# Attention layer in f16 halves: deeper projections and output product, one bank for values, low probabilities on GpSimd

## The diff under test

Queries and keys get a second PSUM bank, four buffers each for their halves, and are projected three units ahead. Values go from two banks to one, and their projection waits for the split of the pair before. The output product moves from two behind to three behind. In VectorE's slot the split of queries and keys moves ahead of the probabilities, the weights' and the values'. From unit 12 the low half of the probabilities is made by GpSimd, and the probabilities have four buffers. A tile's finish is spread over up to 13 slots, two tiles at a time, and tokens of later batches are normalised and turned shortly before they are needed.

```diff
+QK_TURNS = 4
+POOL_LOW_FROM = 12
-        qk_ps = pb("qk_ps")
-        v_ps = [pb("v_ps0"), pb("v_ps1")]
+        qk_ps = [pb("qk_ps0"), pb("qk_ps1")]
+        v_ps = pb("v_ps")
-        X_TILE_AT = {2 * i - 3: i for i in range(2, TILES)}
-        FINISH_FROM = {b * HEADS + HEADS + 2 + a * 7: 2 * b + a for b in range(B - 1) for a in range(2)}
+        X_TURN_AT = {8: 2, 10: 3, 20: 4, 21: 5, 36: 6, 37: 7}
+        X_MOMENTS_AT = {U - 2: i for U, i in X_TURN_AT.items()}
+        FINISH_FROM = {19: 0, 25: 1, 35: 2, 41: 3, 51: 4, 53: 5}
+        SLOTS = UNITS + 6
...
+            # GpSimd
+            def probs_low(n):
+                if exists(n) and n >= POOL_LOW_FROM and n != UNITS - 1:
+                    pool.wait_ge(probs_high_done, n + 1)
+                    nc.gpsimd.tensor_tensor(p_split[:, n % TURNS, 1, :], probs[:, n % TURNS, :],
+                                            p_split[:, n % TURNS, 0, :], ALU.subtract).then_inc(probs_low_by_pool, 1)
+            for U in range(1, SLOTS):
+                weights_high(U)
+                probs_low(U)
+                scale_probs(U + 1)
                 vo_low(U)
...
             # ScalarE
-                queries_keys_high(U + 2)
+                queries_keys_high(U + 3)
...
             # VectorE
+            for U in range(1, SLOTS):
                 negate_scores(U + 1)
                 z_low(U - 2)
...
+                queries_keys_low(U + 2)
                 probs_low(U)
-                if U % 2 == 0:
+                later_weights_low(U + 4)
+                if U % 2 == 0 and U // 2 < PAIRS:
                     values_low(U // 2)
...
                 invert_sums(U + 1)
-                queries_keys_low(U + 2)
-                later_weights_low(U + 4)
...
             # TensorE: project_qk, project_v, values
+                    if n > 1:
+                        pe.wait_ge(qk_split, n - 1)
...
-                    if a == 0 and G > 1:
-                        pe.wait_ge(v_split, G - 1)
+                    if a == 0 and G > 0:
+                        pe.wait_ge(v_split, G)
...
+                    if n > 0:
+                        pe.wait_ge(z_split, n)
...
             for U in range(1, UNITS):
                 scores(U + 1)
-                project_qk(U + 2)
-                attend(U - 2)
+                project_qk(U + 3)
+                attend(U - 3)
                 project_v(U // 2 + 1, U % 2)
```

More of the change, by code:

```diff
@@ L86, in layer_kernel @@
         xn = sb("xn", [P, 2, D], F32)
-        qk_hi = sb("qk_hi", [P, 2, 2 * SEQ], F16)
-        qk_lo = sb("qk_lo", [P, 2, 2 * SEQ], F16)
+        qk_hi = sb("qk_hi", [P, QK_TURNS, 2 * SEQ], F16)
+        qk_lo = sb("qk_lo", [P, QK_TURNS, 2 * SEQ], F16)
         v_hi = sb("v_hi", [P, 2, 2, 2, DH], F16)
         v_lo = sb("v_lo", [P, 2, 2, 2, DH], F16)
-        probs = sb("probs", [P, 2, 3 * P], F32)
+        probs = sb("probs", [P, TURNS, 3 * P], F32)
         p_split = sb("p_split", [P, TURNS, 2, 3 * P], F16)
@@ L160, in layer_kernel @@
         probs_scaled = sem("probs_scaled")
+        probs_low_by_pool = sem("probs_low_by_pool")
         mid_ready = sem("mid_ready")
@@ L225, in exists, with lane_of @@
             return 0 <= n < UNITS
-        def qk_bank(n):
-            return z_ps if n == 1 else qk_ps
         def attention_of(e):
             return o_ps[e // 2 % 2][:, (e % 2) * D:(e % 2 + 1) * D]
-        X_TILE_AT = {2 * i - 3: i for i in range(2, TILES)}
-        FINISH_FROM = {b * HEADS + HEADS + 2 + a * 7: 2 * b + a for b in range(B - 1) for a in range(2)}
+        X_TURN_AT = {8: 2, 10: 3, 20: 4, 21: 5, 36: 6, 37: 7}
+        X_MOMENTS_AT = {U - 2: i for U, i in X_TURN_AT.items()}
+        FINISH_FROM = {19: 0, 25: 1, 35: 2, 41: 3, 51: 4, 53: 5}
+        SLOTS = UNITS + 6
+        def lane_of(e):
+            return (0, 1, 0, 1, 0, 1, 2, 0)[e]
         def finishing(U):
[L243 to L246, removed]
+            return [(e, U - first) for first, e in FINISH_FROM.items() if 0 <= U - first < 13]
         def stats(who, lane, src):
@@ L314, in _ @@
                     load_weights(STAGE + 2 + U)
[L315 to L318, removed]
+                for e, at in finishing(U):
+                    if at == 12:
+                        store(e)
+            for e in range(TILES - 4, TILES):
                 store(e)
@@ L344, in _, with finish @@
                 nc.gpsimd.memset(chosen[lane][:, :], 0.0).then_inc(chosen_cleared, 1)
-            def finish(lane, e, step):
+            def finish(e, step):
+                lane = lane_of(e)
                 if step == "attn rstd":
@@ L374, in finish @@
                                             ALU.add).then_inc(out_ready, 1)
-            STEPS = {0: ("attn rstd", "residual"), 1: ("mid rstd",), 5: ("mix eps",), 6: ("mix rstd", "output")}
+            STEPS = {0: ("attn rstd",), 1: ("residual",), 2: ("mid rstd",), 6: ("mix eps",), 10: ("mix rstd", "output")}
             def weights_high(U):
@@ L407, in _ @@
             weights_high(-1)
[L408 to L414, removed]
-                vo_low(U)
[L416 to L428, removed]
+            scale_probs(1)
+            weights_high(0)
+            vo_low(0)
+            for U in range(1, SLOTS):
+                weights_high(U)
+                probs_low(U)
+                scale_probs(U + 1)
+                vo_low(U)
+                if U in X_MOMENTS_AT:
+                    token_rstd(X_MOMENTS_AT[U])
+                for e, at in finishing(U):
+                    for step in STEPS.get(at, ()):
+                        finish(e, step)
+            for step in ("attn rstd", "mid rstd", "mix eps", "mix rstd"):
+                for e in (TILES - 2, TILES - 1):
+                    finish(e, step)
         @block.scalar
@@ L440, in tokens_high, with finish @@
                 nc.scalar.activation(xT_hi[:, :, i * P:(i + 1) * P],
-                                     aux_ps[i == 1][:, 0:D].rearrange("p (c n) -> p c n", c=KD),
+                                     token_bank[i][:, 0:D].rearrange("p (c n) -> p c n", c=KD),
                                      ACT.Copy).then_inc(x_hi_done, 1)
-            def finish(lane, e, step):
+            def finish(e, step):
+                lane = lane_of(e)
                 if step == "copy mid":
@@ L533, in _ @@
             vo_high(5)
-            for U in range(1, UNITS):
-                e, at = finishing(U)
+            queries_keys_high(3)
+            for U in range(1, SLOTS):
                 z_high(U - 2)
-                if STEPS.get(at) in ("copy mid", "copy chosen"):
-                    finish(0, e, STEPS[at])
                 if U == UNITS - 1:
-                    z_high(U - 1)
                     last_probs_high()
                 probs_high(U)
+                for e, at in finishing(U):
+                    if at in STEPS:
+                        finish(e, STEPS[at])
                 exponentials(U + 1)
-                queries_keys_high(U + 2)
[L545 to L548, removed]
+                queries_keys_high(U + 3)
+                if U - 1 in X_TURN_AT:
+                    tokens_high(X_TURN_AT[U - 1])
                 if U % 2:
@@ L551, in _ @@
                 vo_high(U + 5)
-            z_high(UNITS - 1)
             for step in ("copy mid", "exponentials", "copy chosen"):
-                for lane in (1, 2):
-                    finish(lane, TILES - 3 + lane, step)
+                for e in (TILES - 2, TILES - 1):
+                    finish(e, step)
         @block.vector
@@ L702, in probs_low @@
             def probs_low(n):
-                if exists(n) and n != UNITS - 1:
+                if exists(n) and n < POOL_LOW_FROM:
                     dve.wait_ge(probs_high_done, n + 1)
-                    nc.vector.tensor_tensor(p_split[:, n % TURNS, 1, :], probs[:, n % 2, :],
-                                            p_split[:, n % TURNS, 0, :], ALU.subtract).then_inc(probs_split, 1)
+                    nc.vector.tensor_tensor(p_split[:, n % TURNS, 1, :], probs[:, n % TURNS, :],
+                                            p_split[:, n % TURNS, 0, :], ALU.subtract).then_inc(probs_low_done, 1)
             def last_probs_low():
@@ L770, in _ @@
                 if U == UNITS - 1:
-                    z_low(U - 1)
                     last_probs_low()
+                queries_keys_low(U + 2)
                 probs_low(U)
-                if U - 2 in X_TILE_AT:
-                    token_normalise(X_TILE_AT[U - 2])
-                if U % 2 == 0:
+                later_weights_low(U + 4)
+                if U % 2 == 0 and U // 2 < PAIRS:
                     values_low(U // 2)
-                for step in STEPS.get(at, ()):
-                    finish(0, e, step)
@@ L780, in _ @@
-                invert_sums(U + 1)
-                queries_keys_low(U + 2)
-                later_weights_low(U + 4)
-                if U - 3 in X_TILE_AT:
-                    tokens_low(X_TILE_AT[U - 3])
-                if U in X_TILE_AT:
```

(67 more changed lines are left out.)

125 lines of the change are left out of this document (59 added, 66 removed).

## What the kernel has to compute

```python
def attn(x, W_Q, W_K, W_V, W_O):            # x (4, 256, 256), 16 heads of 128
    q = einsum('bsd,hed->bhse', x, W_Q); k = ...; v = ...
    scores = einsum('bhse,bhme->bhsm', q, k) / sqrt(128)
    pattern = softmax(where(causal, -1e9, scores))
    z = einsum('bhsm,bhme->bhse', pattern, v)
    return einsum('bhse,hde->bsd', z, W_O)

def ffn(hidden, router_weight, router_bias, expert_bias):   # 64 experts, top 8
    scores = softmax(flat @ router_weight.T + router_bias)
    topk_w, topk_idx = top_k(scores, 8)
    return flat * sum(topk_w) + einsum('tk,tkh->th', topk_w, expert_bias[topk_idx])

x = x + layernorm(attn(layernorm(x), W_Q, W_K, W_V, W_O))
x = x + layernorm(ffn(layernorm(x), router_weight, router_bias, expert_bias))
```

## The kernel as it stood

| | before |
|---|---|
| time, median of 3 runs | 293.2 us (292.95 to 293.35) |
| the profiled execution's own time | 292.1 us |
| its span | 290.3 us |
| TensorE matmuls busy | 263.0 us (91%) |
| VectorE busy | 222.3 us (77%) |
| ScalarE busy | 185.6 us (64%) |
| GpSimd busy | 131.9 us (45%) |
| mean granted TensorE clock | 0.989 |
| GpSimd idle before it scales probabilities (L393) | 114.6 us |
| two slots of the weights' phase (token turns at 38.62 and 47.33) | 8.71 us |
| first scores of the first and the last unit | 10.6 and 265.0 us |

### Its profile

How to read it: one execution, slowest core, us unless ns; L and a number is a source line. 1 busy time by engine, 2 the same in 40 slices (tenths; PEclk the granted TensorE clock), 3 DMA queues, 4 the chain that set the end, 5 groups by cost and what they waited for, 6 DMA issues and landing times.

```text
span 290.3 us, 6882 instructions
## 1 busy us (share of the span) xinstructions
PE 263.0 (91%) x2455; PEld 225.5 (78%) x2455; DVE 222.3 (77%) x734; ACT 185.6 (64%) x541; POOL 131.9 (45%) x271
## 2 busy tenths in 40 slices
PE   7959988898999999899998999899998999898672
PEld 7738777787997888789887888789887988796551
DVE  4898988898776777677777877777777777777475
ACT  3876787775765677577675766676675676566220
POOL 5399999973113322632253322632344314631162
PEclk9999999999999999999999999999999999999995
DMA  6997762221225221253213362135221342332101
GB/s 248 398 300 238 142 181 43 54 56 28 56 54 58 56 52 34 54 66 63 56 38 47 72 58 54 30 72 58 56 55 34 68 56 54 49 66 47 25 18 36
DMA packets 55361, 23.47 MB, mean 81 GB/s; under 512 B 51040, under 2 KB 53280, under 8 KB 55328
## 3 DMA queue, kind: packets, MB, share of 16 engines
q1 hardware_dynamic: 55328, 23.05, 36.9%
HBM read 9.60 MB, written 1.05 MB: 37 GB/s over the span
## 4 chain that ended last, share of the span: by engine, by line
PE 54%; POOL 21%; DVE 17%; ACT 3%; issue 3%; POOLq 0%; DVEq 0%; ACTq 0%
PE qk_ps L875 16%; PE o_ps L934 10%; PE v_ps L892 9%; PE s_ps L860 4%; PE z_ps L910 4%; POOL w_lo L402 3%; POOL probs L395 3%; POOL w_hi L386 3%; PE s_ps L857 3%; POOL w_raw L384 3%; DVE qk_lo L719 2%; POOL probs L393 2%; PE z_ps L913 2%; DVE z_lo L687 2%; PE z_ps L944 2%
## 5 line engine op out<-in xcount | busy, mean ns | idle before, releaser
L393 POOL TENSOR_SCALAR probs<-probs,inv_sum 128x128 f32<-128x128 f32 x63 | 24.5, 389 | 114.6 <-DVE inv_sum L727 114.5
L875 PE MATMUL qk_ps<-xT_hi,w_hi 128*128 128x256 f16 x252 | 61.9, 273 | 0.0
L875 PE MATMUL qk_ps<-xT_lo,w_hi 128*128 128x256 f16 x252 | 61.9, 273 | 0.0
L719 DVE SCALAR_TENSOR_TENSOR qk_lo<-qk_ps,qk_hi 128x512 f16<-128x512 f32 x63 | 43.2, 686 | 10.6 <-ACT qk_hi L495 9.3
L875 PE MATMUL qk_ps<-xT_hi,w_lo 128*128 128x256 f16 x252 | 48.1, 273 | 0.0
L462 ACT ACTIVATE z_hi<-z_ps 128x256 f16<-128x256 f32 x64 | 24.6, 384 | 33.4 <-PE z_ps L913 31.9
L486 ACT ACTIVATE probs<-neg_scores,neg_max 128x128 f32<-128x128 f32 x64 | 25.6, 400 | 29.0 <-DVE neg_max L680 28.4
L934 PE MATMUL o_ps<-w_hi,z_hi 128*128 128x256 f16 x128 | 35.1, 274 | 8.9 <-DVE z_lo L687 8.7
L678 DVE CUSTOM_DVE_ANT_0 neg_scores<-s_ps,mask 128x128 f32<-128x128 f32 x64 | 18.4, 287 | 29.3 <-PE s_ps L860 29.3
L705 DVE TENSOR_TENSOR p_split<-probs,p_split 128x384 f16<-128x384 f32 x63 | 37.2, 590 | 2.6 <-ACT p_split L471 2.5
L495 ACT ACTIVATE qk_hi<-qk_ps 128x512 f16<-128x512 f32 x63 | 36.3, 576 | 3.2 <-PE qk_ps L875 3.2
(11 more groups left out here) (152 smaller groups left out, 684.1 us busy)
## 6 DMA issues: line engine op xcount, KB each, us to landing
w_raw<-in_weights_dram SPq DMA_DIRECT2D x16, 512.0 KB, 5.8
out_dram<-out_sb SPq DMA_DIRECT2D x8, 128.0 KB, 2.0
pT<-p_split SPq DMA_TRANSPOSE x63, 2.7
x_sb<-in_x_dram SPq DMA_DIRECT2D x3, 256.0 KB, 8.4
x_sb<-in_x_dram SPq DMA_DIRECT2D x2, 128.0 KB, 2.2
rw_sb<-in_router_w_dram SPq DMA_DIRECT2D x1, 64.0 KB, 8.7
eb_sb<-in_expert_b_dram SPq DMA_DIRECT2D x1, 64.0 KB, 9.2
rb_sb<-in_router_b_dram SPq DMA_DIRECT2D x1, 32.0 KB, 8.5
```

The costliest lines, as they stand in the source:

```text
L393: nc.gpsimd.tensor_scalar(probs[:, s, 0:P], probs[:, s, 0:P], inv_sum[:, s, 0:1], P_SCALE, ALU.mult, ALU.mult)
L719: nc.vector.scalar_tensor_tensor(out=qk_lo[:, n % 2, :], in0=qk_bank(n)[:, :], scalar=QKV_DOWN, in1=qk_hi[:, n % 2, :], op0=ALU.mult, op1= ...
L875: last = nc.tensor.matmul(qk_bank(n)[:, part * SEQ:(part + 1) * SEQ], w[i][:, h, base + c * P:base + (c + 1) * P], xT[j][:, c, cols], star ...
```

## Forecast, written ahead of the run

TensorE sets the pace, about 3.6 us of matmuls per slot. Waits of 12 to 13 us against 9 us back, 0 to 2 us in weights' slots and a shorter tail make +2 to +3 us: 295.5 us, range 289 to 300.

## Timing with the edit

The changed kernel takes 311.9 us (309.5 to 316.0 in four runs) where the kernel before took 293.3 us (292.95 to 294.6 in four): a ratio of 1.06, 95% interval 1.049 to 1.071. It is 18.7 us slower. The prediction had the sign right; the time lies outside its range of 289 to 300 us, 16 us above its 295.5. Some executions fell in a slower, disturbed state of the chip, and the ratios leave them out (here the one of 316.0 us, further down two of the four with both edits and one of the four with v_lo last and the low probabilities on VectorE), so that a ratio and the median beside it can differ a little.

The account below looks back on a forecast made before the run.

Parts of the forecast that it names:

- The wait of 0.5 us per pair in the later batches: TensorE's values' projection, even slots: waits for v_lo of the pair before, 12 to 13 us over the later 24 pairs.
- The 9 us given back: TensorE, later three batches: about 0.2 us waiting per slot, 6.1 us of it for z_lo, would go.
- The weights' slots: p_split and w_lo also precede v_lo: wait 1.6 to 1.9 us per pair, 0 to 2 us more in all.
- The tail: After the last scores: fewer steps between z and the end, 1.5 to 2 us less.
- The strongest way to the other side: VectorE, relieved, runs v_lo in time: bank wait under 0.2 us per pair, about 287 us; chance of faster 0.29.

Follow-up runs that it names:

- both edits: Changed kernel with v_lo first in VectorE's even slots and GpSimd's output of the fifth tile after unit 62's low probabilities: 292.7 us, ratio 0.993.

## Review

### Why the sign was right and the size wrong

The prediction's sum was 3 to 4 us more in the later batches, 0 to 2 us more in the slots in which the weights are split, and 1.5 to 2 us less after the last scores. The traces have 6.6 us more, 4.7 us more and 6.2 us more. The first term had the right wait and too much given back against it, the second was too small, and the third had the wrong sign.

**Main cause.** Projected values now share one PSUM bank, so TensorE can't start a pair's projection before VectorE has made v_lo, the low half of the values, of the pair before, and v_lo stands late in the queue of VectorE's even slots (it is made in every second one), behind work that itself waits for TensorE's scores. TensorE waited 18.2 us for it in all. With v_lo moved to the head of the slot, and nothing else changed, the kernel took 295.9 us in place of 311.9, and the stretch from the first unit's scores to the last unit's fell from 265.7 to 252.5 us (254.4 in the kernel before). With the two banks of values and the projection distance of before, in the otherwise changed kernel, it took 296.6 us. With more work put ahead of v_lo, the low probabilities of 0.46 us, an even slot grew by 0.46 us (4.09 to 4.55) and the kernel took 317.3 us.

**The wait of 0.5 us per pair in the later batches** was forecast from VectorE's order and durations, and is there: quiet even slots of 4.09 us, odd ones of 3.61. That is 0.48 us, up to 11.5 us over 24 pairs (the trace has the wait in 23). With v_lo first the same units took 7.8 us less, and 1.9 us of the difference went the other way in two slots around a late token turn.

**The 9 us given back** was the first step that failed. The prediction took a slot to need 3.6 us of matmuls and 0.2 us of finish work, which the traces bear out, and counted the rest of the measured 4.0 us, near 9 us over the later three batches, as waiting that the change would take away. From unit 16 to unit 63 the scores took 188.2 us before and 194.7 after, 6.6 us more; with up to 11.5 us of new wait only some 5 us came back. With v_lo moved to the head of the slot, so that its wait was gone, the same units took 186.9 us: against the kernel before, 1.2 us came back and not 9. The waits of TensorE that the trace before shows there are 5.9 us (5.2 for z_lo and 0.7 for qk_lo, the low halves of the values product and of queries and keys), and with v_lo first none of them is left, but new ones of 5.7 us stand in their place: 4.1 us for xT_lo, the low half of turned tokens, which the late turns bring, and 1.6 us for transposes of probabilities. One of them, of 2.9 us, was followed by some 3 us at a clock of 0.50; the two slots around it lasted 12.8 us where the kernel before took 7.6. The prediction put nothing down for waits that the late turns bring.

**The weights' slots** were forecast 0 to 2 us slower; units 0 to 16 took 66.3 us before and 71.0 after, 4.7 more. The mechanism was right, its term too small. 2.3 of the 4.7 us lie in the first four slots, with the longest of the waits for v_lo, 2.9 us. In the rest the wait was put at 1.6 to 1.9 us a pair; even slots last 5.69 to 5.94 us, 2.1 to 2.3 us over 3.61. The forecast fits the fast cases of the two operations ahead of v_lo, p_split (the low half of the probabilities) at 0.55 us and w_lo (that of the weights) at 0.68, and between 10 and 72 us they took 0.71 and 0.87 us on the mean. From 20 us on w_lo took 1.09 us all six times that it began while a GpSimd operation on the weights was running, and 0.68 or 0.69 us the five times that none was; qk_lo and v_lo, of the same size but with one operand in PSUM, took 0.67 to 0.69 us whether GpSimd worked or not. The Trainium skill (GPSIMD Engine Reference, Specifications) says that GpSimd's SBUF interface is "Shared with VectorE (contention with DVE instructions in a 2-port perf mode or with two SBUF inputs)". The trace agrees: w_lo and p_split have two SBUF inputs, qk_lo and v_lo one.

**The tail**, from the last unit's scores to the end, was forecast 1.5 to 2 us shorter and came out 6.2 us longer, the largest miss. The prediction looked only at the matmuls after the loop and never followed the last probabilities through their new engine. GpSimd makes the low half in 0.91 us where VectorE took 0.55, and in the last slots it first worked off a tile's norm and output, 2.7 us. The transpose (2.74 us) landed late, TensorE idled 4.0 us, where the tail before had no wait for a transpose, and its clock fell to the 1.2 GHz level for 13 us, so that the output product's six matmuls took 1.46 us in place of 0.83. Nor are there clearly fewer steps, as the forecast had it: a tile's last router matmuls left the tail, but the output product three behind leaves five output products after the last scores, where there were four. With GpSimd's output put behind the low probabilities, and nothing else changed, the kernel took 307.8 us, the wait was 2.0 us and the tail 28.6 us in place of 31.5. With v_lo first and all low probabilities back on VectorE the kernel took 292.0 us, the wait was 1.3 us and the tail 26.8 us, near the 25.3 us of before. The clock's share shows in a pair of traces: with v_lo first alone the wait was 4.2 us and the tail still only 28.6 us, as the clock there was back at 1.00 by 274 us, some 3 us after TensorE resumed, whereas in the changed kernel it stayed down for 13 us. The order of the work in the two tails is the same, so about 2.9 of the 6.2 us are the longer time at 0.50, by one trace each. The Trainium skill (TensorE: Matmul & The Clock Gate, What's actually happening) says that "the default state is throttled, and activity releases the throttle"; the traces agree as far as they go, with 0.50 after both idle stretches and 1.00 after work, in the changed kernel late in 24 back-to-back transposes, with v_lo first already during the products ahead of them. Why the one came back so much sooner stays open.

**The strongest way to the other side** was that VectorE, relieved of 0.55 us per slot, would have v_lo ready in time. VectorE was relieved, and it idled 83.2 us for scores, but v_lo stood in its queue behind the scores' negation, which waits for TensorE, so the relief brought it forward by 0.46 us in an even slot (317.3 us without the relief) and no further. With v_lo at the head of the slot the kernel took 292.0 us even with the low probabilities back on VectorE. The order counted here for more than the load.

The loss adds up in the traces: 6.6, 4.7 and 6.2 us make 17.5 us, against 17.4 us between the two spans.

### What to carry to other kernels

When a buffer goes from two copies to one, find in the freeing engine's queue what stands ahead of the operation that frees it: here the latest wait in front of it set the time at which the buffer came free, although the engine was idle a quarter of the span. If its operand is ready by then, move it to the head; here one moved line brought the ratio from 1.060 to 1.012, 14 to 16 us. And when work moves to another engine, follow the last unit's chain through that engine's own queue up to the end, where no further unit hides it; here TensorE's clock went from 1.00 to 0.50 on top, after 2.0 us of waiting in one trace and 4.0 in another. A turn moved close to its use can become a wait of its own: here 2.4 us, and 2.9 us with the clock's fall behind it.

### What the runs showed of the hardware that was not expected

- TensorE's clock fell at the start too, in kernels that project queries and keys three ahead. There TensorE waits 2.9 us for w_lo of the fourth head before the loop. With v_lo first the granted clock was 0.50 from 18 to 21 us, and the step from unit 1's scores to unit 2's took 8.3 us; it took 6.8 us in the changed kernel's profiled execution, where the clock held, and 4.2 us with two ahead.
- The same stop in the tail, 4.0 and 4.2 us, was followed by 13 us at the low level in one trace and by about 3 us in the other, which makes tails of 31.5 and 28.6 us of the same work. In mid-kernel the clock stayed at 1.00 after a stop of 2.4 us and was at 0.50 after one of 2.9 us.
- VectorE's w_lo, with both inputs in SBUF, took 1.09 us when it began beside a running GpSimd operation, and 0.68 us otherwise.
